# Fetching every fourth source tile early, and adding bias terms from PSUM, in a five-layer graph kernel

## The chip, the cores and the metric

The kernel runs on one core of a Trainium2 chip. The metric is device time in microseconds, the median of three runs; a separate profiled execution gives the trace. Lower is better.

## The reference, cut to what matters

There are 50,000 nodes of 128 float32 features and 25,000 edges (src, dst, one of 8 types, 128 edge features), sorted by dst. Two relational layers are followed by three convolutions:

```python
h  = relu(layernorm(x))
h1 = relu(h @ (SW1 + I) + segment_sum((h @ W1[type])[src], dst)) + b1
x2 = x + h1 @ SW2 + segment_sum((h1 @ W2[type])[src], dst) + b2
h  = relu(layernorm(x2)); h2 = h
for W, b, last in ((W0, b0, False), (W1, b1, False), (W2, b2, True)):
    agg = segment_sum(h[src] + edge, dst)
    r = (agg @ W + b) / sqrt(max(indegree, 1))
    h = r if last else relu(r + h)
out = x2 + h
```

All arithmetic is float32.

## The kernel before, in words

Nodes lie in 98 groups of 512, edges in 196 tiles of 128 (one edge per partition). Only nodes that receive an edge differ from the plain dense result, so each such node has a "slot", the position of its last edge. Five stages follow each other, with a barrier of all engines between them. In a stage each engine runs its own list of instructions, written out in a loop over steps t; the skews (T, SCAN, W, OUT and so on) say how many steps behind tile t an operation stands. Engines meet only at semaphores, and each engine works its list in order.

1. `dense_and_slots`. SP loads x and stores results, and VectorE, ScalarE and TensorE do the layer norm and the dense products for all nodes. Beside that, GpSimd runs its own list: 196 scatters ("puts", L613) write slot numbers into the table `row_of_node`; it waits until all have landed; then 165 gathers ("gets", L620, `EARLY_GETS`) read for each tile of edges the row of its source node into `state_idx`.
2. `relational_first`. For each tile GpSimd issues two gathers by indirect DMA: x[src] into a ring of 14 tiles (L693) and the pair of rows of the destination (L697). VectorE takes the statistics of x[src] (L758), ScalarE normalizes (L803), TensorE transposes (L842), multiplies by the typed weights (L834) and sums per destination (L828). GpSimd's second gather waits until tile n-14 has left the stage (`h_set`).
3. `relational_second`. For each tile GpSimd gathers the source rows (L923) by `state_idx`. During the first `LATE` = 31 tiles it also issues the 31 gets that stage 1 left over (L927), one behind each gather. VectorE turns the finished `state_idx` into `row_idx` and `slot_idx` once, at step `LATE` + 20.
4. `conv(3)`, `conv(4)`, `conv(5)`. For each tile GpSimd gathers h[src] into `state` (L1184 in the first, L1188 in the others); TensorE transposes the state and the edge features into one PSUM accumulation (L1299, L1301); VectorE runs a segmented scan along the edges (L1246); TensorE multiplies by the weights (L1308); VectorE scales by 1/sqrt(degree) and adds the residual (L1264). In `conv(5)` GpSimd also scatters each finished tile to the result (L1194), eight tiles behind its gather.

The bias terms of a convolution come in twice. ScalarE writes bias/sqrt(degree) of each tile into the SBUF ring `shift` (L1279), and VectorE adds seven tiles of it to the loaded residual in one instruction (L1254). In the first two convolutions VectorE also adds the bias, broadcast from SBUF, to seven tiles of `state` in place (L1271), and ScalarE applies a ReLU to that (L1287). Both adds read two tensors in SBUF.

PSUM holds four buffers for transposes and four for products (`PS` = 4), which are all eight banks, and the scan's output ring `agg_t` has four places too.

Of the kernel before, what the change touches and what calls it, by code (L numbers as in the profile page):

```python
# [24 lines left out]
P = 128  # L25
# [8 lines left out]
EARLY_GETS = 165  # L34
# [10 lines left out]
PS = 4  # L45
# [51 lines left out]
class Program:  # L97
# [24 lines left out]
    def build(self):  # L122
        nc = self.nc
        with ExitStack() as ctx:
# [27 lines left out]
            self.dense_and_slots()  # L152
            self.relational_first()
# [11 lines left out]
    def dense_and_slots(self):  # L165

        nc, ins = self.nc, self.ins
        with ExitStack() as ctx:
# [73 lines left out]
            slots_got = [sem(f"slots_got{i}") for i in range(RING)]  # L242
            ends_loaded, edges_loaded, rows_loaded, line_loaded, dense_loaded, rest_loaded = (
# [344 lines left out]
            def _(pool):  # L588
# [33 lines left out]
                for r in range(RING):  # L622
                    pool.wait_ge(slots_got[r], 16 * ((EARLY_GETS - 1 - r) // RING + 1))


    def relational_first(self):

        nc = self.nc
        with ExitStack() as ctx:
# [53 lines left out]

            def group(a, g, ring):

                return a[:, g % (ring // U) * U:(g % (ring // U) + 1) * U]

            @block.gpsimd
            def _(pool):
                for n in range(TILES):  # L690
                    r = n % RING
                    wait_for(pool, h0_set, n - RING + 1)
                    pool.indirect_dma_start(src_x[:, r, :], None, self.ins["x"][:, :],  # L693
                                            bass.IndirectOffsetOnAxis(ap=self.ends_idx[:, n, 0:1], axis=0)).then_inc(src_got[r], 16)
# [31 lines left out]
            def _(v):  # L726
# [6 lines left out]
                for t in range(TILES + DRAIN):  # L733
# [22 lines left out]
                    if m is not None:  # L756
                        v.wait_ge(src_got[m % RING], 16 * (m // RING) + 16)
                        nc.vector.bn_stats(stats[:, m % U, :], src_x[:, m % RING, :]).then_inc(stats_set, 1)  # L758
# [31 lines left out]
            def _(act):  # L790
                for t in range(TILES + DRAIN):
# [7 lines left out]
                    if n is not None:  # L799
                        b = n % RING  # L800
                        act.wait_ge(shift_set, n + 1)
                        wait_for(act, t_done, n - U + 1)
                        nc.scalar.activation(src_h[:, n % U, :], src_x[:, b, :], ACT.Relu, bias=shift[:, b:b + 1],  # L803
                                             scale=rstd[:, b:b + 1]).then_inc(h0_set, 1)
# [310 lines left out]
    def conv(self, layer):  # L1115
# [3 lines left out]
        with ExitStack() as ctx:  # L1119
# [5 lines left out]
            def sem(name):  # L1125
# [18 lines left out]
            t_done, agg_set, p_done, out_set, out_relu, local_set, local_relu, shift_set, res_set = (  # L1144
                sem("t_done"), sem("agg_set"), sem("p_done"), sem("out"),
                sem("out_relu"), sem("local"), sem("local_relu"), sem("shift"), sem("res_set"))
# [9 lines left out]
            T, SCAN, W, OUT = 3, 4, 6, 8  # L1156
# [7 lines left out]
            def half_at(t, skew):  # L1164

                n = at(t, skew)
                return n // U if n is not None and n % U == 0 else None

# [6 lines left out]
            def along(a, n):  # L1175

                return a if n % 2 == 0 else a[:, ::-1]
# [56 lines left out]
            def _(v):  # L1234
                for t in range(TILES + DRAIN):
                    n = at(t, SCAN)
                    if n is not None:
                        s, prev = n % PS, (n - 1) % PS
# [5 lines left out]
                        wait_for(v, p_done, n - PS + 1)  # L1244
                        wait_for(v, agg_set, n)
                        nc.vector.tensor_tensor_scan(along(agg_t[:, s, :], n), along(self.joins[:, n * P:(n + 1) * P], n),  # L1246
                                                     along(t_ps[s][:, 0:P], n), agg_t[:, prev, end:end + 1] if n else 0.0,
                                                     ALU.mult, ALU.add).then_inc(agg_set, 1)
                    g = half_at(t, FOLD)
                    if g is not None:  # L1250

                        v.wait_ge(res_loaded[g % 2], 16 * (g // 2) + 16)
                        v.wait_ge(shift_set, U * g + U)
                        nc.vector.tensor_tensor(half(res, g), half(res, g), half(shift, g), ALU.add).then_inc(res_set, 1)  # L1254
                    n = at(t, OUT)
                    if n is not None:
                        s, r = n % PS, n % RING
                        v.wait_ge(p_done, n + 1)
                        v.wait_ge(res_set, n // U + 1)
# [7 lines left out]
                    if g is not None and not last_layer:  # L1267

                        v.wait_ge(t_done, U * g + U)
                        own = state[:, U * g:U * g + U, :]  # L1270
# [3 lines left out]
            def _(act):  # L1274
                for t in range(TILES + DRAIN):
# [14 lines left out]
            def _(pe):  # L1290
                for t in range(TILES + DRAIN):
# [12 lines left out]
                    if n is not None:  # L1304
# [3 lines left out]
                        nc.tensor.matmul(p_ps[s][:, 0:P], agg_t[:, s, :], w[:, :], start=True, stop=True).then_inc(p_done, 1)  # L1308
# [56 lines left out]
```

## Time and profile before

| | |
|---|---|
| median of 3 runs | 2616.19 us (2615.59 to 2617.78) |
| profiled execution | 2612.5 us |
| span of its instructions | 2610.8 us |
| mean granted TensorE clock | 0.802 of full speed |
| busy: TensorE, VectorE, ScalarE, GpSimd | 1832.8, 1780.9, 1253.9, 1815.3 us |
| VectorE L1254, x84 | 89.7 us, 1068 ns each |
| VectorE L1271, x56 | 60.5 us, 1080 ns each |
| ScalarE L1279, x588 | 179.9 us, 387 ns each |
| GpSimd L693, x196 | 185.3 us, 945 ns each |

No engine is busy for more than 70% of the span, because the stages have different limits. Each stage has to be read by itself: which engine works without a gap in it, and what ends the waits of the others. For GpSimd an instruction's length and the distance between two starts both matter: between two of its DMA instructions lie about 0.30 us that the profile lists as idle, and this is the cost of issuing the next one, not a wait for anybody.

### The profile page before, as it was taken

What the parts mean: (1) busy time and instruction counts of PE and PEld (TensorE: products, weight loads), DVE (VectorE), ACT (ScalarE), POOL (GpSimd) and SP (SyncE); (2) the same over time, 40 slices, a digit from 0 to 9 for tenths busy, and PEclk for the clock granted to TensorE, in tenths of its full rate; (3) what the DMA queues carried; (4) which work ended last, traced back from release to release, by engine and by line L of the source; (5) the groups of instructions that cost most, each with busy time, mean ns of one, the idle gap of its engine ahead of it and who ended that gap; (6) DMA issues with size and microseconds to landing.
All of it is one profiled execution on the core that took longest, in us unless ns stands there. A gap on an engine that the chain in (4) does not pass through costs nothing. (4 is left out here: it accounts for less than half of the span.)

```text
span 2610.8 us, 42520 instructions
## 1 busy us (share of the span) xinstructions
PE 1832.8 (70%) x9807; PEld 1553.8 (60%) x9807; DVE 1780.9 (68%) x6794; ACT 1253.9 (48%) x3555; POOL 1815.3 (70%) x1778
## 2 busy tenths in 40 slices
PE   5888898288888897999999946665555544444443
PEld 5766776177777775888888845554555422323332
DVE  6999999177777775899999957665666633333332
ACT  6999999133343343777777734433434311010100
POOL 7777677777777775744444167776777677777777
PEclk9999999599999998999999966766676655555555
DMA  9999997255555554555555466664545422222221
GB/s 220 250 289 294 355 337 266 81 171 180 189 179 192 185 178 149 168 201 198 191 188 190 141 188 200 209 197 150 163 150 155 147 79 78 78 79 78 73 82 52
DMA packets 293032, 453.74 MB, mean 174 GB/s; under 512 B 49248, under 2 KB 187262, under 8 KB 292788
## 3 DMA queue, kind: packets, MB, share of 16 engines
q1 hardware_dynamic: 227778, 363.33, 43.6%
q0 software_dynamic: 59648, 85.12, 11.6%
q10 hardware_dynamic: 5362, 2.57, 0.4%
q8 instruction: 88, 1.44, 0.2%
q14 instruction: 156, 1.28, 0.2%
HBM read 275.70 MB, written 193.30 MB: 180 GB/s over the span
## 5 line engine op out<-in xcount | busy, mean ns | idle before, releaser
L1299 PE MATMUL c_t_ps<-ident,state 128*128 128x128 f32 x588 | 250.1, 425 | 553.1 <-DMA state<-h_table,slot_idx 433.9
L1246 DVE TENSOR_TENSOR_SCAN c_agg_t<-joins,c_agg_t,c_t_ps 128x128 f32<-128x128 uint8 x585 | 278.3, 476 | 521.1 <-PE c_t_ps L1301 516.4
L1188 POOL DMA_INDIRECT state<-h_table,slot_idx x392 | 420.3, 1072 | 139.5 <-issue 94.2
L1299 PEld LDWEIGHTS c_t_ps<-ident,state 128*128 128x128 f32 x588 | 113.4, 193 | 640.9 <-DMA state<-h_table,slot_idx 511.8
L834 PE MATMUL r_y_ps<-w,r_ht_masked 128*128 128x256 f32 x1568 | 392.5, 395 | 56.9 <-DVE r_msg L764 56.7
L1279 ACT ACTIVATE c_shift<-gb,isd_col 128x128 f32<-128x128 f32 x588 | 179.9, 387 | 444.1 <-DVE c_res L1254 435.3
L1102 PE MATMUL r_y_ps<-w,r_ht_masked 128*128 128x256 f32 x1568 | 373.0, 381 | 0.3 <-DVE r_msg L1009 0.3
L923 POOL DMA_INDIRECT r_src_p<-px_table,state_idx x196 | 200.5, 1023 | 228.6 <-PE r_t_ps L1112 189.3
L834 PEld LDWEIGHTS r_y_ps<-w,r_ht_masked 128*128 128x128 f32 x1568 | 295.4, 199 | 97.7 <-issue 63.1
L1308 PE MATMUL c_p_ps<-gw,c_agg_t 128*128 128x128 f32 x1176 | 343.0, 392 | 5.0 <-DVE c_out_h L1264 4.7
L1102 PEld LDWEIGHTS r_y_ps<-w,r_ht_masked 128*128 128x128 f32 x1568 | 284.4, 191 | 31.2 <-issue 0.4
L1308 PEld LDWEIGHTS c_p_ps<-gw,c_agg_t 128*128 128x128 f32 x1176 | 292.8, 306 | 10.7 <-DVE c_agg_t L1246 7.9
L1184 POOL DMA_INDIRECT state<-h_table,row_idx x196 | 208.3, 1063 | 111.8 <-POOLq L120 52.4
L1194 POOL DMA_INDIRECT result<-c_out_h,end_idx x196 | 211.9, 1081 | 60.1 <-issue 51.6
L613 POOL DMA_INDIRECT row_of_node<-slot_ids,end_idx x196 | 197.9, 1009 | 61.6 <-issue 41.8
L1301 PE MATMUL c_t_ps<-ident,c_edge 128*128 128x128 f32 x588 | 230.5, 392 | 0.0
L693 POOL DMA_INDIRECT r_src_x<-in_x,ends_idx x196 | 185.3, 945 | 63.3 <-issue 48.7
L697 POOL DMA_INDIRECT r_pair<-px_table,ends_idx x196 | 186.1, 949 | 59.7 <-issue 52.4
L620 POOL DMA_INDIRECT state_idx<-row_of_node,src_c x165 | 172.1, 1043 | 57.9 <-issue 49.4
L1264 DVE SCALAR_TENSOR_TENSOR c_out_h<-c_p_ps,isd_col,c_res 128x128 f32<-128x128 f32 x588 | 192.4, 328 | 0.4 <-PE c_p_ps L1308 0.2
L1284 ACT ACTIVATE c_out_h<-c_out_h 128x896 f32<-128x896 f32 x56 | 53.3, 951 | 288.2 <-DVE c_out_h L1264 288.2
L803 ACT ACTIVATE r_src_h<-r_src_x,r_shift,r_rstd 128x128 f32<-128x128 f32 x196 | 95.5, 487 | 169.2 <-DVE r_shift L768 169.2
(132 smaller groups left out, 4372.5 us busy)
## 6 DMA issues: line engine op xcount, KB each, us to landing
px_table<-x_ring SPq DMA_DIRECT2D x98, 512.0 KB, 10.9
c_edge<-in_edge SPq DMA_DIRECT2D x84, 448.0 KB
x_ring<-in_x SPq DMA_DIRECT2D x98, 256.0 KB
result<-res_ring SPq DMA_DIRECT2D x98, 256.0 KB
h_table<-h_ring SPq DMA_DIRECT2D x98, 256.0 KB
r_dst_bc<-dst_f SPq DMA_DIRECT2D x56, 448.0 KB, 7.3
r_pair_bc<-pairs SPq DMA_DIRECT2D x56, 448.0 KB
px_table<-r_pair SPq DMA_DIRECT2D x28, 896.0 KB, 4.7
```

The costliest lines, as they stand in the source:

```text
L613: pool.indirect_dma_start(self.row_of_node[:, :], bass.IndirectOffsetOnAxis(ap=self.end_idx[:, n:n + 1], axis=0), slot_ids[:, n:n + 1], No ...
L834: last = nc.tensor.matmul(y_ps[n % 2][:, 0:2 * P], ht_masked[:, n % U, q, :], self.w1[:, 2 * q:2 * q + 2, :].rearrange("c r o -> c (r o)") ...
L923: pool.indirect_dma_start(src_p[:, n % RING, :], None, half_rows, bass.IndirectOffsetOnAxis(ap=self.state_idx[:, n:n + 1], axis=0)).then_i ...
L1102: last = nc.tensor.matmul(y_ps[n % 2][:, 0:2 * P], ht_masked[:, n % U, q, :], self.w2[:, 2 * q:2 * q + 2, :].rearrange("c r o -> c (r o)") ...
L1184: pool.indirect_dma_start(state[:, n, :], None, source[:, :], bass.IndirectOffsetOnAxis(ap=idx[:, n:n + 1], axis=0)).then_inc(gathered[n % ...
L1188: pool.indirect_dma_start(state[:, n, :], None, source[:, :], bass.IndirectOffsetOnAxis(ap=idx[:, n:n + 1], axis=0), bounds_check=EP - 1, ...
L1194: pool.indirect_dma_start(self.out[:, :], bass.IndirectOffsetOnAxis(ap=self.end_idx[:, n:n + 1], axis=0), out_h[:, n % RING, :], None, bou ...
L1246: nc.vector.tensor_tensor_scan(along(agg_t[:, s, :], n), along(self.joins[:, n * P:(n + 1) * P], n), along(t_ps[s][:, 0:P], n), agg_t[:, p ...
L1264: nc.vector.scalar_tensor_tensor(out=out_h[:, r, :], in0=p_ps[s][:, 0:P], scalar=self.isd_col[:, n:n + 1], in1=res[:, r, :], op0=ALU.mult, ...
L1299: nc.tensor.matmul(t_ps[s][:, 0:P], state[:, n, :], self.ident[:, :], start=True, stop=False, is_transpose=True)
L1301: nc.tensor.matmul(t_ps[s][:, 0:P], edge[:, r, :], self.ident[:, :], start=False, stop=True, is_transpose=True).then_inc(t_done, 1)
L1308: nc.tensor.matmul(p_ps[s][:, 0:P], agg_t[:, s, :], w[:, :], start=True, stop=True).then_inc(p_done, 1)
```

## The change

In stage 1, GpSimd gathers x[src] of every fourth tile (0, 4, 8, ...), 49 gathers in all, into a new SBUF tensor `src_early`. They stand between the puts and the wait for the puts. `EARLY_GETS` falls from 165 to 108, so 57 gets move to stage 3, where `LATE` grows from 31 to 88. In stage 2 the first gather is left out for every fourth tile, and VectorE and ScalarE read that tile from `src_early`.

In the convolutions, ScalarE writes the bias term of a tile into one PSUM bank `shift_ps` of four places, and VectorE adds it to the residual in two pieces for a group of seven tiles (four and three) instead of one. ScalarE writes a tile only after the piece before has been added. The bias of the in-place add is copied once into another PSUM bank, `bias_ps`. To make room, `PS` falls from 4 to 3, and `agg_t` grows to seven places.

```diff
-EARLY_GETS = 165
+EARLY_GETS = 108
+AHEAD_TILES = 4
-PS = 4
+PS = 3
+PART = 4
...
                 pool.wait_ge(edges_loaded, 2 * 16)
+                for n in range(TILES // AHEAD_TILES):
+                    wait_for(pool, src_got[n % RING], 16 * (n // RING))
+                    pool.indirect_dma_start(self.src_early[:, n, :], None, ins["x"][:, :],
+                                            bass.IndirectOffsetOnAxis(ap=src_c[:, AHEAD_TILES * n:AHEAD_TILES * n + 1], axis=0)
+                                            ).then_inc(src_got[n % RING], 16)
                 for r in range(RING):
                     pool.wait_ge(slots_put[r], 16 * TURNS)
                 for n in range(EARLY_GETS):
...
+            def early(n):
+                return n % AHEAD_TILES == 0
+            def src_rows(n):
+                return self.src_early[:, n // AHEAD_TILES, :] if early(n) else src_x[:, n % RING, :]
...
-                    wait_for(pool, h0_set, n - RING + 1)
-                    pool.indirect_dma_start(src_x[:, r, :], None, self.ins["x"][:, :],
+                    if not early(n):
+                        wait_for(pool, h0_set, n - RING + 1)
+                        pool.indirect_dma_start(src_x[:, r, :], None, self.ins["x"][:, :],
...
-            shift = sb("shift", [P, RING, P])
-            agg_t = sb("agg_t", [P, PS, P])
+            agg_t = sb("agg_t", [P, U, P])
+            shift_ps = ctx.enter_context(nc.psum_tensor(f"c{layer}_shift_ps", [P, PART, P], F32))
+            bias_ps = ctx.enter_context(nc.psum_tensor(f"c{layer}_bias_ps", [P, 512], F32))
...
-                        wait_for(v, p_done, n - PS + 1)
+                        wait_for(v, p_done, n - U + 1)
...
-                    g = half_at(t, FOLD)
-                    if g is not None:
-                        v.wait_ge(res_loaded[g % 2], 16 * (g // 2) + 16)
-                        v.wait_ge(shift_set, U * g + U)
-                        nc.vector.tensor_tensor(half(res, g), half(res, g), half(shift, g), ALU.add).then_inc(res_set, 1)
+                    n = at(t, FOLD)
+                    if n is not None and n % U in (0, PART):
+                        r, size = n % RING, PART if n % U == 0 else U - PART
+                        v.wait_ge(res_loaded[n // U % 2], 16 * (n // RING) + 16)
+                        v.wait_ge(shift_set, n + size)
+                        nc.vector.tensor_tensor(res[:, r:r + size, :], res[:, r:r + size, :], shift_ps[:, 0:size, :],
+                                                ALU.add).then_inc(res_set, 1)
...
-                        nc.vector.tensor_tensor(own, own, bias[:, None, :].broadcast_to([P, U, P]), ALU.add).then_inc(local_set, 1)
+                        nc.vector.tensor_tensor(own, own, bias_ps[:, None, 0:P].broadcast_to([P, U, P]), ALU.add).then_inc(local_set, 1)
...
-                    n = at(t, 0)
+                    n = at(t, SHIFT)
                     if n is not None:
-                        wait_for(act, res_set, n // U - 1)
-                        nc.scalar.activation(shift[:, n % RING, :], bias[:, :], ACT.Copy,
+                        wait_for(act, res_set, part_of(n))
+                        nc.scalar.activation(shift_ps[:, n % U % PART, :], bias[:, :], ACT.Copy,
                                              scale=self.isd_col[:, n:n + 1]).then_inc(shift_set, 1)
```

Here `SHIFT` is 3, and `part_of(n)` is the running number of the piece that holds tile n (two per group).

## Rows read from the trace of the kernel before

**Rows 1.** Busy time by stretch: start, end, length, five engines, clock, DMA share, GB/s:

```profile
264.00:497.00 233.00, 168.86 (x1145) 136.94 (x1143) 189.31 (x926) 189.80 (x495) 172.09 (x165) 0.91 0.75 269
497.00:1009.00 512.00, 436.84 (x2160) 373.02 (x2160) 378.67 (x1570) 190.86 (x589) 371.36 (x392) 0.94 0.55 177
1509.00:1777.00 268.00, 161.10 (x769) 141.99 (x770) 179.40 (x435) 106.33 (x247) 208.26 (x196) 0.68 0.67 201
2077.00:2611.00 534.00, 214.88 (x784) 159.17 (x784) 169.60 (x420) 59.53 (x195) 411.98 (x392) 0.51 0.26 77
```

**Rows 2.** GpSimd's gathers and scatters by line: shortest, median, longest in ns; first and last start:

```profile
L613 POOL DMA_INDIRECT row_of_node<-slot_ids,end_idx x196: 966/972/1457, 6.6 to 262.9; - x196
L620 POOL DMA_INDIRECT state_idx<-row_of_node,src_c x165: 940/945/1438, 271.8 to 492.9; - x165
L697 POOL DMA_INDIRECT r_pair<-px_table,ends_idx x196: 942/946/1062, 499.1 to 987.3; - x196
L1184 POOL DMA_INDIRECT state<-h_table,row_idx x196: 940/944/1832, 1509.1 to 1775.8; - x196
L1188 POOL DMA_INDIRECT state<-h_table,slot_idx x196: 992/997/1872, 1787.5 to 2066.1; - x196
L1188 POOL DMA_INDIRECT state<-h_table,slot_idx x196: 992/1020/1368, 2077.0 to 2595.9; - x196
L1194 POOL DMA_INDIRECT result<-c_out_h,end_idx x196: 971/1005/1792, 2088.9 to 2607.5; - x196
```

**Rows 3.** Groups of GpSimd's instructions in the three convolutions: busy us, mean ns, idle before:

```profile
L1184 POOL DMA_INDIRECT state<-h_table,row_idx x196 | 208.3, 1063 | 111.8 <-POOLq L120 52.4 <-issue 43.0 <-PE c_t_ps L1301 16.5
L1188 POOL DMA_INDIRECT state<-h_table,slot_idx x196 | 220.2, 1123 | 70.2 <-issue 43.9 <-PE c_t_ps L1301 15.5 <-POOLq L120 10.7
L1188 POOL DMA_INDIRECT state<-h_table,slot_idx x196 | 200.1, 1021 | 69.3 <-issue 50.3 <-POOLq L120 9.9 <-DVE c_out_h L1264 5.2
L1194 POOL DMA_INDIRECT result<-c_out_h,end_idx x196 | 211.9, 1081 | 60.1 <-issue 51.6 <-DVE c_out_h L1264 6.9 <-DMA result<-c_out_h,end_idx 1.2
```

**Rows 4.** Who waited for whom at the end of the puts: total, times, longest:

```profile
POOL state_idx L620 <- DMA row_of_node<-slot_ids,end_idx: 7.9, 1, 7.9
```

**Rows 5.** Timeline across the first stage border: start, length, idle before in brackets:

```profile
499.80 0.36 DVE L728 TENSOR_SCALAR r_least_one<-count_ps 128x196 f32<-128x196 f32 x1 [39.33 <-PE count_ps L817]
```

**Rows 6.** Timeline of the first convolution, GpSimd and VectorE alone:

```profile
1645.07 1.07 DVE L1254 TENSOR_TENSOR c_res<-c_res,c_shift 128x896 f32<-128x896 f32 x1
1645.63 1.33 POOL L1184 DMA_INDIRECT state<-h_table,row_idx  x1 [0.31 <-PE c_t_ps L1301]
1646.95 1.08 DVE L1271 TENSOR_TENSOR state<-state,gb 128x896 f32<-128x896 f32 x1
1647.26 1.59 POOL L1184 DMA_INDIRECT state<-h_table,row_idx  x1 [0.30 <-PE c_t_ps L1301]
```

**Rows 7.** Timeline of the dense stage, one put and one add:

```profile
96.31 0.97 POOL L613 DMA_INDIRECT row_of_node<-slot_ids,end_idx  x1 [0.30 <-issue]
96.93 0.67 DVE L411 TENSOR_TENSOR x_ring<-p_ps,b 128x512 f32<-128x512 f32 x1
```

**Rows 8.** Timeline of TensorE in the first relational stage, two tiles in a row:

```profile
768.03 0.27 PE L842 MATMUL r_t_ps<-ident,r_src_h 128*128 128x128 f32 x1
770.09 0.27 PE L842 MATMUL r_t_ps<-ident,r_src_h 128*128 128x128 f32 x1
```

**Rows 9.** Timeline of TensorE in the second relational stage, tiles 4, 20, 28, 88, 192:

```profile
1027.55 0.42 PE L1111 MATMUL r_t_ps<-ident,r_src_p 128*128 128x128 f32 x1
1067.26 0.33 PE L1111 MATMUL r_t_ps<-ident,r_src_p 128*128 128x128 f32 x1 [1.65 <-DMA r_src_p<-px_table,state_idx]
1088.26 0.27 PE L1111 MATMUL r_t_ps<-ident,r_src_p 128*128 128x128 f32 x1
1232.40 0.27 PE L1111 MATMUL r_t_ps<-ident,r_src_p 128*128 128x128 f32 x1
1481.39 0.27 PE L1111 MATMUL r_t_ps<-ident,r_src_p 128*128 128x128 f32 x1
```

More of the change, by code:

```diff
@@ L151, in build @@
             self.join_col = sb("join_col", [P, TILES])
-            self.dense_and_slots()
-            self.relational_first()
+            with ExitStack() as first:
+                self.src_early = first.enter_context(nc.sbuf_tensor("src_early", [P, TILES // AHEAD_TILES, P], F32))
+                self.dense_and_slots()
+                self.relational_first()
             self.relational_second()
@@ L242, in dense_and_slots @@
             slots_got = [sem(f"slots_got{i}") for i in range(RING)]
+            src_got = [sem(f"early_got{i}") for i in range(RING)]
             ends_loaded, edges_loaded, rows_loaded, line_loaded, dense_loaded, rest_loaded = (
@@ L682, in at, with arrivals @@
                 return t - skew if 0 <= t - skew < TILES else None
+            def early(n):
+                return n % AHEAD_TILES == 0
+            def arrivals(n):
+                return len([m for m in range(n % RING, n + 1, RING) if not early(m)])
+            def src_rows(n):
+                return self.src_early[:, n // AHEAD_TILES, :] if early(n) else src_x[:, n % RING, :]
             def group(a, g, ring):
@@ L756, in _ @@
                     if m is not None:
-                        v.wait_ge(src_got[m % RING], 16 * (m // RING) + 16)
-                        nc.vector.bn_stats(stats[:, m % U, :], src_x[:, m % RING, :]).then_inc(stats_set, 1)
+                        if not early(m):
+                            v.wait_ge(src_got[m % RING], 16 * arrivals(m))
+                        nc.vector.bn_stats(stats[:, m % U, :], src_rows(m)).then_inc(stats_set, 1)
                     n = at(t, PICK)
@@ L802, in _ @@
                         wait_for(act, t_done, n - U + 1)
-                        nc.scalar.activation(src_h[:, n % U, :], src_x[:, b, :], ACT.Relu, bias=shift[:, b:b + 1],
+                        nc.scalar.activation(src_h[:, n % U, :], src_rows(n), ACT.Relu, bias=shift[:, b:b + 1],
                                              scale=rstd[:, b:b + 1]).then_inc(h0_set, 1)
@@ L1269, in _ @@
                         v.wait_ge(t_done, U * g + U)
+                        v.wait_ge(bias_kept, 1)
                         own = state[:, U * g:U * g + U, :]
-                        nc.vector.tensor_tensor(own, own, bias[:, None, :].broadcast_to([P, U, P]), ALU.add).then_inc(local_set, 1)
+                        nc.vector.tensor_tensor(own, own, bias_ps[:, None, 0:P].broadcast_to([P, U, P]), ALU.add).then_inc(local_set, 1)
             @block.scalar
             def _(act):
+                if not last_layer:
+                    nc.scalar.activation(bias_ps[:, 0:P], bias[:, :], ACT.Copy).then_inc(bias_kept, 1)
                 for t in range(TILES + DRAIN):
-                    n = at(t, 0)
+                    n = at(t, SHIFT)
                     if n is not None:
-                        wait_for(act, res_set, n // U - 1)
-                        nc.scalar.activation(shift[:, n % RING, :], bias[:, :], ACT.Copy,
+                        wait_for(act, res_set, part_of(n))
+                        nc.scalar.activation(shift_ps[:, n % U % PART, :], bias[:, :], ACT.Copy,
                                              scale=self.isd_col[:, n:n + 1]).then_inc(shift_set, 1)
@@ L1307, in _ @@
                         wait_for(pe, out_set, n - PS + 1)
-                        nc.tensor.matmul(p_ps[s][:, 0:P], agg_t[:, s, :], w[:, :], start=True, stop=True).then_inc(p_done, 1)
+                        nc.tensor.matmul(p_ps[s][:, 0:P], agg_t[:, n % U, :], w[:, :], start=True, stop=True).then_inc(p_done, 1)
 def program(nc, ins, out):
```

18 lines of the change are left out of this document (11 added, 7 removed).

## The prediction, written before the changed kernel was run

> **What bounds the kernel now.** I read the busy time by stretch first, because a share over the whole span hides that the stages have different limits [rows 1]. Then I read GpSimd's lines, its timeline and the waits, and asked in each stage whether the distance between two of its starts is more than the instruction and the 0.30 us of issue [rows 2 to 4].
>
> In the first relational stage GpSimd's 392 gathers start from 499.1 (the second of tile 0) to 987.3: 488.2 us over 390 steps, 1.252 us per gather and 2.504 per tile [rows 2]. A gather's median is 0.946, and with the issue gap that is 1.25, so GpSimd works without a pause and sets the pace. TensorE is busy 437 of 512 us there at a granted clock of 0.94 [rows 1]. Two tiles in a row start 2.06 us apart on it when it has everything [rows 8], so it can follow a faster GpSimd, but not much faster.
>
> The dense stage ends by GpSimd too: VectorE's first instruction of the next stage had been idle for 39.33 us [rows 5], so the other engines were done at 499.80 - 39.33 = 460.5, while the last get starts at 492.9 [rows 2].
>
> In the second relational stage TensorE sets the pace, except at its start. From tile 88 to tile 192 tiles start (1481.39 - 1232.40) / 104 = 2.394 us apart; from 4 to 28, where a get follows each gather, (1088.26 - 1027.55) / 24 = 2.530 [rows 9].
>
> The convolutions are GpSimd's again: first starts to last starts are 266.7, 278.6 and 530.5 us [rows 2], with busy time and issue gaps filling them [rows 3]. TensorE is busy 161 of 268 us in the first and 215 of 534 in the last, at clocks of 0.68 and 0.51 [rows 1]; it waits.
>
> **Stage 1: fewer instructions and one wait less.** Gets start 221.1 us over 164 steps apart, 1.348 each [rows 2]. From the end of the last put (262.9 + 0.97) to the end of the last get (492.9 + 0.94) 230.0 us pass, 7.9 of them the wait for the puts to land [rows 4]. The change has 49 gathers and 108 gets there, 157 x 1.348 = 211.6, and the gathers cover the wait: -18.4 us. The price of an x gather beside the dense work isn't in the trace. At stage 2's 1.252 per gather the step gives -23; if each is held up like the longest get (1.438 + 0.30) it gives +1. I take the get's 1.348, which is the same instruction beside the same VectorE work. What could be late next: GpSimd would end near 475.5, the others at 460.5. The 49 x 64 KB = 3.2 MB take 12 us at that stretch's 269 GB/s [rows 1]; pushed wholly in front of the dense loads they move 460.5 to 472.5, still under cover.
>
> **Stage 2: 49 gathers fewer.** 343 x 1.252 = 429.4 instead of 392 x 1.252 = 490.8: -61.3 us. The floor of TensorE is 196 x 2.06 = 404, VectorE is busy for 379 in the stretch [rows 1], and both lie under 429. But GpSimd's pace becomes 2.19 per tile, and TensorE's spare time falls from 0.44 to 0.13 us per tile, so it makes up more slowly for a gather that lands late. I take one tile, 2 us, of it as lost at the end: -59. The other end: one late landing in each group of seven tiles, of the size of TensorE's wait at tile 20 of the next stage (1.65 us, [rows 9]), never made up, gives 2.06 + 1.65 / 7 = 2.30 per tile, 450 us, -40. The three of four gathers that stay keep their order, and the second gather's wait for `h_set` stands where it stood. What is queued behind it is the next tile's first gather, which VectorE's statistics wait for.
>
> **Stage 3: 57 gets more.** GpSimd issues two instructions per tile for 88 tiles instead of 31. Each tile costs 2.530 instead of 2.394: 57 x 0.136 = +7.8 us. TensorE can't go below 2.394, so the lower end is 0; with stage 1's 1.348 for each of the two instructions a tile takes 2.70 and the step costs +17. I take the measured pace of this same stretch. VectorE's conversion of `state_idx` moves from step 51 to step 108, when the last get has been issued for 20 tiles: nothing.
>
> **The convolutions: adds that no longer hold up GpSimd.** In the timeline VectorE's L1254 runs from 1645.07 to 1646.14, and the gather that starts under it takes 1.33 us; L1271 runs from 1646.95 to 1648.03, and the gather under it takes 1.59 [rows 6]. The median is 0.944 [rows 2]. I count 113 gathers and scatters over 0.1 us too long in the three convolutions, and each lies over one of these two adds; one of each stands in the rows. Both adds read two tensors in SBUF. L411 in the dense stage is the same operation with one operand in PSUM: the put that it falls on takes 0.97, its usual time [rows 2, 7]. Of 154 puts and gets over an L411 alone none is long; of 107 over L425, the dense stage's add with both operands in SBUF, 65 are. After the change each of the two adds reads one tensor from PSUM.
>
> The price is busy time minus count times median [rows 2, 3]: 208.3 - 196 x 0.944 = 23.3 us; 220.2 - 196 x 0.997 = 24.8; in the last, gathers 200.1 - 196 x 1.020 = 0.2 and scatters 211.9 - 196 x 1.005 = 14.9. Together -63.2 us, all on GpSimd's unbroken chain. The ends are 0 (the operand makes no difference) and -63.2; L411 is the nearest row, so I take the second.
>
> What it adds: the residual add goes from 1.07 us to two pieces, four tiles at L411's 0.67 and three at about 0.54 (an estimate, by elements above L411's length), 0.15 us more per group, 4 us per convolution. VectorE is busy 179 of 268 us there [rows 1], so GpSimd's chain hides it; bare, it would be 12 us. ScalarE writes as many tiles as before and is busy 106 of 268. Its wait for the piece before holds up only its ReLUs, which wait for the same VectorE step anyway. The copy of the bias is one instruction while the first gather is in flight. Three buffers instead of four take one step of slack from TensorE; per tile it is busy 161.1 / 196 = 0.82 us and VectorE 0.92, and GpSimd needs 1.25, so they fit while they overlap.
>
> **Sum.** -18.4 - 59 + 7.8 - 63.2 = -132.8 us. The profiled execution's 2612.5 becomes 2479.7. The median of the runs stood 3.7 us above it (2616.2), so I forecast 2483 us, 5.1% faster.
>
> **Rivals.** *TensorE takes over in the first relational stage.* The 2.30 us per tile above: 2483 + 19 = 2502, and 2512 if stage 3 is at its dear end as well. For it: spare time of only 0.13 us. Against it: GpSimd may run up to 14 tiles ahead, which buffers late landings once TensorE lags. Chance 0.15.
>
> *The add blocks GpSimd wherever its operands lie.* Then what holds GpSimd up is the add's output in SBUF or its length, the 63.2 us stay, and the time is 2546. For it: all rows with a PSUM operand have it as the first input, and the change makes it the second. Against it: L411 writes 512 elements to SBUF and holds up nothing. Chance 0.06. The Trainium skill ("SBUF — State Buffer", section "Who interferes with whom") bears on this from both sides. It says that a VectorE instruction with two SBUF inputs contends with a GpSimd instruction that reads SBUF, and also that an earlier probe saw tensor_tensor not stalling DMA, which it infers from descriptor generation needing only the write interface. By the second statement the move to PSUM is worth nothing and this rival's time follows; the 113 long instructions and the timeline agree with the first.
>
> *Slower: with three buffers TensorE and VectorE take turns.* The product of tile n needs the output of tile n-3, which VectorE issues after the scan that needs the transpose just before it. If the two stop overlapping, a tile takes 0.82 + 0.92 = 1.74 us; over 195 steps that is 339, so the first two convolutions lengthen by 73 and 61 instead of shrinking, the third (2.71 per tile) doesn't notice, and the sum is -18.4 - 59 + 7.8 - 14.9 + 134 = +49, a median of 2665. It decides from where these two convolutions lose the 84.5 us won elsewhere, 0.22 per tile on 1.37 and 1.43. Against it: four buffers had spare room, and the loop has two steps for one round. Chance 0.03.
>
> **From these to the numbers.** My forecast has 0.74; 0.02 is left for a change that does nothing measurable, say if gains and an unseen cost cancel. The forecast's cheap ends (-23, -61, 0, -63) give 2469; the dear end of stage 3 and the bare 12 us of the split add together give 2505, stage 1's alone 2502. The range 2464 to 2520 adds the first rival and some room; it leaves out the other two and the last case. A measurement of this kernel can tell about 0.2%, 5 us, from no change. Faster: 0.74 + 0.15 + 0.06 = 0.95; same 0.02; slower 0.03.
>
> **What would show it.** Right: the last get ends near 475 with no wait for puts ahead of the first; the first relational stage's last gather starts some 61 us earlier after its first; TensorE's tiles 4 to 80 of the next stage come 2.53 apart; means of the gathers and scatters in the convolutions fall to their medians, 0.94, 1.00, 1.02 and 1.00 us. Wrong: gathers over 1.2 us under L1254 or L1271; GpSimd waiting for `h_set` or TensorE for VectorE in stage 2; GpSimd waiting for a transpose in a convolution.

## The result

The changed kernel takes 2483.86 us in the median of four runs (2480.54 to 2487.64), against 2616.8 for the kernel before. The ratio is 0.9493, 95% interval 0.9476 to 0.9509. I had forecast 2483. In a second comparison the ratio was 0.9499 (0.9481 to 0.9517).

Its profiled execution took 2480.5 us, with a span of 2478.8. Busy time by stretch shows where the time went (start and end, length, then busy time and count on TensorE, its weight loads, VectorE, ScalarE and GpSimd, then the granted clock, the DMA share, GB/s); it answers to [rows 1]:

```profile
264.00:482.00 218.00, 174.71 (x1174) 141.23 (x1172) 195.78 (x959) 195.88 (x510) 165.65 (x158) 0.95 0.87 312
482.00:933.00 451.00, 414.68 (x2160) 358.95 (x2160) 377.82 (x1570) 190.22 (x589) 324.30 (x343) 0.98 0.59 194
1440.00:1695.00 255.00, 167.19 (x784) 135.19 (x784) 186.93 (x476) 111.63 (x254) 184.77 (x196) 0.71 0.71 215
1961.00:2479.00 518.00, 217.44 (x784) 160.43 (x784) 171.29 (x448) 60.47 (x194) 396.21 (x392) 0.50 0.27 80
```

The end of the first stage, the first relational stage, the first and the last convolution are all shorter. GpSimd's busy time falls in the stage where gathers were taken out (371 to 324 us) and in the convolutions, where none was taken out (208 to 185 in the first). The lines behind that, with shortest, median and longest instruction in ns and the first and last start, answer to [rows 2]; first the 49 early gathers, then the gets, stage 2's second gather, the convolutions' gathers (one line each) and the scatters:

```profile
L624 POOL DMA_INDIRECT src_early<-in_x,src_c x49: 940/945/1394, 264.1 to 328.2; - x49
L631 POOL DMA_INDIRECT state_idx<-row_of_node,src_c x108: 940/944/1440, 329.4 to 476.1; - x108
L720 POOL DMA_INDIRECT r_pair<-px_table,ends_idx x196: 942/946/1020, 481.7 to 909.6; - x196
L1214 POOL DMA_INDIRECT state<-h_table,row_idx x196: 940/944/951, 1439.8 to 1683.2; - x196
L1218 POOL DMA_INDIRECT state<-h_table,slot_idx x196: 992/997/1012, 1695.1 to 1948.7; - x196
L1218 POOL DMA_INDIRECT state<-h_table,slot_idx x196: 991/1020/1028, 1960.8 to 2463.9; - x196
L1224 POOL DMA_INDIRECT result<-c_out_h,end_idx x196: 971/1005/1022, 1972.5 to 2475.5; - x196
```

The number to look at is the last of the three, the longest. In the convolutions it was 1832, 1872, 1368 and 1792 ns, now it is 951, 1012, 1028 and 1022, with the same medians. Not one gather or scatter is long any more.

The stages compare like this, each from GpSimd's first gather in it to its first in the next (the first stage from the start of the span, the convolutions to its end):

| stage | before | after | difference | forecast |
|---|---|---|---|---|
| dense and slots | 497.8 | 481.7 | -16.1 | -18.4 |
| first relational | 512.0 | 451.3 | -60.7 | -59 |
| second relational | 499.3 | 506.8 | +7.5 | +7.8 |
| convolutions | 1101.7 | 1039.0 | -62.7 | -63.2 |

### The profile page after: what moved, and what is told of

It reads as the page before. It is cut to its first block and busy times, and to the rows that moved or that the text cites. A ratio compares the mean times of both kernels' runs of the same rounds, so it can differ in the third digit from the quotient of the medians.

```text
span 2478.8 us, 42810 instructions
## 1 busy us (share of the span) xinstructions
PE 1826.1 (74%) x9807; PEld 1525.2 (62%) x9807; DVE 1784.0 (72%) x6878; ACT 1257.1 (51%) x3557; POOL 1749.8 (71%) x1778
## 5 line engine op out<-in xcount | busy, mean ns | idle before, releaser
L1314 ACT ACTIVATE c_shift_ps<-gb,isd_col 128x128 f32<-128x128 f32 x588 | 187.5, 357 | 698.0 <-DVE c_res L1285 695.4
L1218 POOL DMA_INDIRECT state<-h_table,slot_idx x392 | 395.0, 1008 | 140.8 <-issue 104.5
L858 PE MATMUL r_y_ps<-w,r_ht_masked 128*128 128x256 f32 x1568 | 374.5, 382 | 19.0 <-DVE r_msg L788 18.9
L1126 PE MATMUL r_y_ps<-w,r_ht_masked 128*128 128x256 f32 x1568 | 372.4, 381 | 0.0
L858 PEld LDWEIGHTS r_y_ps<-w,r_ht_masked 128*128 128x128 f32 x1568 | 284.4, 191 | 53.4 <-issue 22.6
L947 POOL DMA_INDIRECT r_src_p<-px_table,state_idx x196 | 198.4, 1012 | 167.9 <-PE r_t_ps L1136 118.2
L1343 PEld LDWEIGHTS c_p_ps<-gw,c_agg_t 128*128 128x128 f32 x1176 | 282.2, 295 | 51.9 <-DVE c_agg_t L1276 31.5
L1126 PEld LDWEIGHTS r_y_ps<-w,r_ht_masked 128*128 128x128 f32 x1568 | 284.3, 191 | 30.6
L1214 POOL DMA_INDIRECT state<-h_table,row_idx x196 | 185.0, 944 | 111.6 <-POOLq L122 52.1
L1224 POOL DMA_INDIRECT result<-c_out_h,end_idx x196 | 196.7, 1003 | 59.9 <-issue 50.1
L716 POOL DMA_INDIRECT r_src_x<-in_x,ends_idx x147 | 138.8, 945 | 44.8 <-issue 37.2
L504 ACT ACTIVATE h_ring<-x_ring,shift,rstd 128x128 f32<-128x128 f32 x392 | 164.9, 528 | 8.4 <-issue 7.5
L524 ACT ACTIVATE h_ring<-x_ring,shift,rstd 128x128 f32<-128x128 f32 x392 | 165.6, 538 | 0.0
L1064 DVE SCALAR_TENSOR_TENSOR r_ht_masked<-r_m_ps,b_col,r_pair_bc 128x512 f32<-128x512 f32 x196 | 140.9, 719 | 2.9 <-ACT r_m_ps L1090 2.9
## 6 DMA issues: line engine op xcount, KB each, us to landing
px_table<-x_ring SPq DMA_DIRECT2D x98, 512.0 KB, 11.5
```

The costliest lines, as they stand in the source:

```text
L858: last = nc.tensor.matmul(y_ps[n % 2][:, 0:2 * P], ht_masked[:, n % U, q, :], self.w1[:, 2 * q:2 * q + 2, :].rearrange("c r o -> c (r o)") ...
L947: pool.indirect_dma_start(src_p[:, n % RING, :], None, half_rows, bass.IndirectOffsetOnAxis(ap=self.state_idx[:, n:n + 1], axis=0)).then_i ...
L1126: last = nc.tensor.matmul(y_ps[n % 2][:, 0:2 * P], ht_masked[:, n % U, q, :], self.w2[:, 2 * q:2 * q + 2, :].rearrange("c r o -> c (r o)") ...
L1218: pool.indirect_dma_start(state[:, n, :], None, source[:, :], bass.IndirectOffsetOnAxis(ap=idx[:, n:n + 1], axis=0), bounds_check=EP - 1, ...
L1224: pool.indirect_dma_start(self.out[:, :], bass.IndirectOffsetOnAxis(ap=self.end_idx[:, n:n + 1], axis=0), out_h[:, n % RING, :], None, bou ...
L1314: nc.scalar.activation(shift_ps[:, n % U % PART, :], bias[:, :], ACT.Copy, scale=self.isd_col[:, n:n + 1]).then_inc(shift_set, 1)
```

## The experiments

All times are medians, and each ratio is to the kernel before in the same comparison (its medians were 2612 to 2617 us). Stage lengths are from each run's profiled execution, measured as in the table above.

### Each half alone

The kernel before with the changed `conv`, nothing else:

```diff
-PS = 4
+PS = 3
+PART = 4
...
+            shift_ps = ctx.enter_context(nc.psum_tensor(f"c{layer}_shift_ps", [P, PART, P], F32))
+            bias_ps = ctx.enter_context(nc.psum_tensor(f"c{layer}_bias_ps", [P, 512], F32))
...
```

> The three convolutions of the changed kernel in the kernel before, nothing else. Theory (an add with only one input in SBUF doesn't hold up GpSimd, and the two parts of the change are independent): the convolutions lose 63 us as in the changed kernel, 2617 - 63 = 2554 us, the first three stages stay at 2617's lengths, and no gather or scatter of a convolution is over 1.1 us. Rival (the gain of the convolutions needs the earlier stages' new timing): 2580 or more.

Measured: 2551.1 us, ratio 0.9769 (0.9752 to 0.9785). The convolutions take 1038.6 us, with no gather or scatter over 1.03, the stages before them 497.7, 513.1 and 501.3.

The changed kernel with the old `conv`:

```diff
-PS = 3
-PART = 4
+PS = 4
...
+            shift = sb("shift", [P, RING, P])
+            agg_t = sb("agg_t", [P, PS, P])
...
```

> The early gathers and the moved gets with the old convolutions. Theory: stages 1 to 3 move by -16, -61 and +8 us as in the changed kernel, 2617 - 69 = 2548 us, and the convolutions keep about 63 us of long gathers. Rival (part of the gain of the first stages was given by the convolutions or the other way round): more than 6 us away from 2548.

Measured: 2542.9 us, ratio 0.9736 (0.9718 to 0.9754). The stages take 484.7, 451.4, 507.5 and, for the convolutions, 1103.5 us. The two halves together would give 1 - 0.0231 - 0.0264 = 0.9505; the whole gave 0.9493. With intervals of some 0.0017 to either side on each, nothing speaks against their being independent, as expected.

### What makes a gather long

The changed kernel, only with its two bias buffers in SBUF:

```diff
-            shift_ps = ctx.enter_context(nc.psum_tensor(f"c{layer}_shift_ps", [P, PART, P], F32))
-            bias_ps = ctx.enter_context(nc.psum_tensor(f"c{layer}_bias_ps", [P, 512], F32))
+            shift_ps = sb("shift_sb", [P, PART, P])
+            bias_ps = sb("bias_sb", [P, P])
```

> The changed kernel with its two bias buffers of the same size in SBUF instead of PSUM; the two pieces, the three PSUM buffers and every wait stay. Theory (what holds up GpSimd is that both inputs of the add lie in SBUF): gathers and scatters of 1.2 to 1.9 us come back under the adds, three adds per group of seven tiles now, and the convolutions take 55 to 75 us more, 2539 to 2559 us. Rival (the shorter pieces, the larger scan ring or the new place of ScalarE's writes made the gain): 2484 us and no long gather.

Measured: 2514.4 us, ratio 0.9627 (0.9609 to 0.9645). Long gathers come back, so the rival falls; but the convolutions take 1069.7 us, which is only about half of what I expected to come back. GpSimd's groups in the convolutions (busy us, mean ns, idle before; L1218 is the second and the third convolution together), to be read beside [rows 3]:

```profile
L1214 POOL DMA_INDIRECT state<-h_table,row_idx x196 | 199.9, 1020 | 111.6 <-POOLq L122 52.2 <-issue 46.0 <-PE c_t_ps L1336 13.4
L1218 POOL DMA_INDIRECT state<-h_table,slot_idx x392 | 406.6, 1037 | 140.0 <-issue 103.9 <-POOLq L122 21.2 <-PE c_t_ps L1336 14.0
L1224 POOL DMA_INDIRECT result<-c_out_h,end_idx x196 | 201.6, 1028 | 59.9 <-issue 37.0 <-DVE c_out_h L1296 21.1 <-DMA result<-c_out_h,end_idx 1.2
```

With both buffers in PSUM the same three lines are busy for 185.0, 395.0 and 196.7 us. So the long ones cost 14.9 + 11.6 + 4.9 = 31.4 us. The scatters of the last convolution, which meet only the residual add, lose 4.9 us where they lost 15 before the change.

The timeline of the kernel before shows more, when one looks at which of the two began first:

```profile
1568.12 0.94 POOL L1184 DMA_INDIRECT state<-h_table,row_idx  x1 [0.30 <-PE c_t_ps L1301]
1568.23 1.06 DVE L1254 TENSOR_TENSOR c_res<-c_res,c_shift 128x896 f32<-128x896 f32 x1
1570.10 1.08 DVE L1271 TENSOR_TENSOR state<-state,gb 128x896 f32<-128x896 f32 x1
1570.62 1.38 POOL L1184 DMA_INDIRECT state<-h_table,row_idx  x1 [0.30 <-PE c_t_ps L1301]
```

The first gather begins at 1568.12, the add L1254 begins 0.11 us later and runs beside it for 0.83 us, and the gather takes its usual 0.94. The second gather begins at 1570.62 while L1271 has been running since 1570.10; it takes 1.38 and ends at 1572.00, 0.82 us after the add's end at 1571.18. In the first convolution 46 gathers began under one of the two adds. In 41 of them the add had 0.14 to 1.01 us left, and these ended 0.81 to 0.83 us after it; in [rows 6] it is 0.82 both times. The other five had under 0.1 us left and took their usual time. In 31 cases an add began inside a gather that no earlier add held up, and none of these gathers was longer than 0.95 us. (In one more both began at 1527.42, and the gather took its usual time.) So in this stage a gather is held up only by an add that runs already when it begins. It behaves as if it came to a point some 0.12 us behind its beginning (0.94 - 0.82), waited there for the add's end and then did the rest. The price is what is left of the add, less these 0.12 us. A shorter add has less left. It isn't less often running here, because the two pieces take 0.67 + 0.54 us in this run, together a little more than the 1.07 of the one add.

That can be tried by changing the length of the add, and with it the time at which ScalarE writes its input. The run above, with the residual add in one piece of seven tiles:

```diff
-PART = 4
+PART = 7
...
-            T, SCAN, SHIFT, W, OUT = 3, 4, 3, 6, 8
+            T, SCAN, SHIFT, W, OUT = 3, 4, 0, 6, 8
...
-                return 2 * (n // U) + (n % U >= PART)
+                return n // U
```

> The run with the bias buffers in SBUF, but with the residual add in one piece of seven tiles again instead of four and three. That run gave back only half of the convolutions' 63 us. Theory (a gather is held up only if the add already runs when it begins, and then until about 0.1 us behind the add's end, so what an add costs goes with the square of its length): the whole 55 to 63 us come back, 2537 to 2547 us against a kernel before of 2617, ratio 0.970 to 0.974, and the scatters of the third convolution lose about 15 us to long ones instead of 5. Rival (the other half was given by the buffers: three in PSUM, seven for the scan): as in the run with two pieces, ratio 0.963.

Measured: 2545.8 us, ratio 0.9733 (0.9717 to 0.9750). The same three groups:

```profile
L1214 POOL DMA_INDIRECT state<-h_table,row_idx x196 | 211.3, 1078 | 111.6 <-POOLq L122 52.1 <-issue 48.5 <-PE c_t_ps L1336 11.0
L1218 POOL DMA_INDIRECT state<-h_table,slot_idx x392 | 419.0, 1069 | 140.0 <-issue 96.9 <-POOLq L122 21.1 <-PE c_t_ps L1336 18.3
L1224 POOL DMA_INDIRECT result<-c_out_h,end_idx x196 | 211.7, 1080 | 59.9 <-issue 41.9 <-DVE c_out_h L1296 16.5 <-DMA result<-c_out_h,end_idx 1.2
```

Against both buffers in PSUM that is 26.3 + 24.0 + 15.0 = 65.3 us more. Some 3 us of it are not the adds': the medians are 2 to 3 ns longer in this profile (947 ns for 944 in the first line). By each line's own median the long ones cost 62.5 us, all of what the change had won and as much as before it. The three PSUM buffers and the scan's seven places were the same as in the run with two pieces; only the bias buffer has seven places instead of four, and ScalarE writes it earlier and waits once per group. So the input in PSUM makes the whole gain when it is there, and where it isn't, splitting the add gave half of it in these runs.

How the split saves that half is only in part explained. Counted by the add under which a gather began, the residual add costs 34.2 us in the kernel before, 10.3 in two pieces and 32.5 in one piece again; the in-place add costs 29.5, 21.1 and 30.8, though its own length is 1.08 us in all three. As many gathers and scatters began under the pieces as under the whole add before (75 and 73), but with 0.26 us left in the mean instead of 0.60. By the square of the length, which I had expected, two pieces would cost (0.67 x 0.67 + 0.54 x 0.54) / (1.07 x 1.07) = 0.65 of one add; they cost 0.30 of it. So it also counts at which moments the adds fall among the gathers, and no run here separates that from the length.

### Where the first half's 69 us come from

The change does two things ahead of the convolutions, and each was taken away alone. Without the early gathers:

```diff
-                for n in range(TILES // AHEAD_TILES):
+                for n in range(0):
...
-                return n % AHEAD_TILES == 0
+                return False
```

> The changed kernel without the 49 early gathers: stage 2 fetches every tile itself as before, the 57 gets stay in stage 3. Theory: GpSimd then ends stage 1's list near 419 us, the dense work (460 to 466 us) ends the stage, so stage 2 starts 28 to 33 us earlier than in the kernel before; stage 2 is as long as before (512 us), stage 3 is 7.5 us longer, the convolutions 63 us shorter: 2528 to 2533 us. Rival (GpSimd alone ends stage 1): 2489 us. Rival (stage 2 gains by TensorE's clock or by DMA traffic, not by the number of gathers): stage 2 well under 500 us.

Measured: 2532.9 us, ratio 0.9699 (0.9669 to 0.9728). The gets and the first gather of stage 2:

```profile
L631 POOL DMA_INDIRECT state_idx<-row_of_node,src_c x108: 940/945/1437, 271.9 to 420.1; - x108
L716 POOL DMA_INDIRECT r_src_x<-in_x,ends_idx x196: 940/944/1037, 471.6 to 959.2; - x196
```

GpSimd has its last get out at 420.1, and stage 2 still starts only at 471.6: the dense work ends the stage now. Stage 2 takes 511.4 us, as before the change. Of the 73 us by which GpSimd's list became shorter (493.9 to 421.0), 26 arrived.

With the early gathers, but all 165 gets in stage 1:

```diff
-EARLY_GETS = 108
+EARLY_GETS = 165
```

> The changed kernel with the 49 early gathers but with 165 gets in stage 1 and 31 in stage 3, as before. Theory (an early gather only moves 1.25 us of GpSimd from stage 2 to stage 1, and what wins is that the 57 gets go to stage 3 where TensorE hides them): GpSimd's list of stage 1 ends near 550 us, stage 2 starts 52 to 60 us later than in the kernel before and is 61 us shorter, stage 3 is as before, the convolutions 63 us shorter; 2545 to 2556 us against 2617, ratio 0.972 to 0.977, the same as the convolutions' part alone. Rival (the early gathers are worth their 61 us by themselves): ratio 0.953 or less.

Measured: 2544.1 us, ratio 0.9725 (0.9709 to 0.9742). The gets, and stage 2's second gather:

```profile
L631 POOL DMA_INDIRECT state_idx<-row_of_node,src_c x165: 941/947/1441, 330.3 to 547.9; - x165
L720 POOL DMA_INDIRECT r_pair<-px_table,ends_idx x196: 945/949/1057, 553.2 to 982.4; - x196
```

Stage 2 starts 55 us later than in the kernel before (553.2 against 497.8) and is 59.5 us shorter. An early gather by itself carries its 1.25 us from one stage in which GpSimd sets the end to another. I had expected no gain; the ratio is 0.0044 below that of the convolutions' half alone, about 12 us, of which the first two stages of this profile show 4. The covered wait for the puts (7.9 us before, [rows 4]) is the likeliest source; I didn't try it alone.

Against the convolutions' half alone (0.9769) the moved gets alone are thus worth 0.0070 or 18 us, the early gathers alone 12, and both together 0.0276 or 72, with some 6 to 9 us of uncertainty on each. The 57 gets that went to stage 3, where TensorE hides all but 0.13 us of each, made the free time; the early gathers filled it with work from a stage that GpSimd also limits.

### The slower rival, one step harder

Two PSUM buffers of each kind instead of three:

```diff
-PS = 3
+PS = 2
```

> The changed kernel with two PSUM buffers for transposes and two for products instead of three. Theory (TensorE and VectorE still overlap and GpSimd's 1.25 us per tile stays the longest): within 8 us of the changed kernel, ratio to the kernel before 0.949 to 0.952. Rival (my slower rival, one step harder: they take turns, 0.82 + 0.92 = 1.74 us per tile): the first two convolutions at 340 us each, about 160 us more, ratio 1.01.

Measured: 2487.4 us, ratio 0.9507 (0.9491 to 0.9523); the convolutions take 1041.3 us. The stretch of the first convolution:

```profile
1447.00:1704.00 257.00, 189.16 (x784) 145.09 (x784) 191.14 (x476) 112.15 (x255) 184.90 (x196) 0.62 0.70 213
```

TensorE is busy for 189 of 257 us instead of 167 of 255, at a clock of 0.62 instead of 0.71, and GpSimd for 184.90 instead of 184.77. It still works without a gap, so the fewer buffers cost next to nothing. The rival of engines that take turns was wrong by more than one step.

### A faster version

The dense stage has an add of the same kind, L425, and 65 of the puts and gets that fell on it were long. It can read the product from PSUM, with the two bias rows added up once:

```diff
+                    link(nc.vector.tensor_tensor(b2g[:, :], self.b2[:, :], self.gb[2][:, :], ALU.add))
...
-                        nc.vector.tensor_tensor(tiles(res[:, r2, :]), x2[:, r2, :, :], each(self.gb[2]), ALU.add).then_inc(res_set, 1)
+                        nc.vector.tensor_tensor(tiles(res[:, r2, :]), tiles(p2[(j - LN2) % 2][:, :]), each(b2g), ALU.add).then_inc(res_set, 1)
...
+                        wait_for(pe, res_set, g - 1)
```

> The changed kernel with one more add that reads only one input from SBUF: the dense stage's result add takes the product from PSUM and a sum of the two bias rows, made once; TensorE waits for that add too before it overwrites the product. The two bias rows are added in another order. Theory: no put or get of stage 1 is over 1.1 us, the puts end near 257 instead of 264, GpSimd's list near 453 instead of 477, and the dense work, at 466 to 470, ends the stage: 7 to 11 us faster than the changed kernel, ratio to the kernel before 0.945 to 0.947. Rival (the puts are long for another reason): stage 1 as in the changed kernel, ratio 0.949. Slower than the changed kernel if TensorE's longer wait for its product buffers makes the dense work longer than 477 us.

Measured: 2476.6 us (2464.6 to 2485.7), ratio 0.9482 (0.9458 to 0.9507). The puts, the gets and stage 2's second gather:

```profile
L622 POOL DMA_INDIRECT row_of_node<-slot_ids,end_idx x196: 966/972/1057, 6.6 to 255.8; - x196
L634 POOL DMA_INDIRECT state_idx<-row_of_node,src_c x108: 940/944/949, 318.4 to 452.0; - x108
L723 POOL DMA_INDIRECT r_pair<-px_table,ends_idx x196: 942/946/1029, 465.5 to 893.4; - x196
```

The longest put takes 1057 ns instead of 1457 [rows 2], the list ends near 453, as expected, and stage 2 starts at 465.5 instead of 481.7. But the four runs lay far apart, and the interval overlaps that of the changed kernel. So both were measured once more.

> The changed kernel itself, for a comparison on one chip with the next two. 2480 to 2488 us, ratio 0.949 to the kernel before; GpSimd's list of stage 1 ends near 477 us and sets the stage's end.

> The dense add from PSUM once more, with more rounds: its four runs lay 21 us apart, the changed kernel's 7. Theory (GpSimd's list now ends near 453 us, so the dense work with its DMA traffic ends stage 1, and that varies from run to run): 6 to 12 us faster than the changed kernel in the median, with the runs further apart than those. Rival (noise, no gain): the same median.

Measured: the changed kernel 2482.7 us (2482.1 to 2484.9), ratio 0.9499; with the dense add from PSUM 2475.2 us (2462.5 to 2480.2), ratio 0.9463 (0.9440 to 0.9486). That is 7.5 us in the median. The two intervals still touch, but each of its six runs was faster than each of the changed kernel's five. The wider spread is there again. The dense work ends this kernel's first stage, and its end does vary from one execution to the next (see stage 1 in the next section); that this alone makes the spread isn't shown.

Stage 1 can take more gathers then. On top of the dense add from PSUM:

```diff
-AHEAD_TILES = 4
+AHEAD_TILES = 3
+EARLY = 58
...
-AHEAD = 4
+AHEAD = 3
...
-                return n % AHEAD_TILES == 0
+                return n % AHEAD_TILES == 0 and n < EARLY * AHEAD_TILES
```

> The dense add from PSUM, and 58 early gathers instead of 49: every third tile up to tile 171. The x loads of the dense stage run three groups ahead instead of four, to make room in SBUF. Theory: nine gathers more fit into stage 1's slack (GpSimd's list ends near 464 us, the dense work at 460 to 470), stage 2 has 334 gathers, 334 x 1.252 = 418 instead of 429 us, while TensorE needs 2.06 x 196 = 404: 7 to 11 us faster than the kernel with the dense add alone, about 2464 us, ratio 0.942. Rival (TensorE's floor plus late landings already bind at 2.09 us per tile): stage 2 within 4 us of the one with 49. Slower if the shorter reach of the x loads makes the dense work longer.

Measured: 2458.4 us (2457.1 to 2467.8), ratio 0.9407 (0.9388 to 0.9426), faster than both kernels. The gets, stage 2's second gather and stage 3's first:

```profile
L635 POOL DMA_INDIRECT state_idx<-row_of_node,src_c x108: 940/944/952, 329.5 to 463.1; - x108
L724 POOL DMA_INDIRECT r_pair<-px_table,ends_idx x196: 942/946/1033, 481.1 to 897.9; - x196
L951 POOL DMA_INDIRECT r_src_p<-px_table,state_idx x196: 938/944/1870, 920.8 to 1374.1; - x196
```

The last get starts at 463.1, as expected, and stage 2 takes 920.8 - 481.1 = 439.7 us, 11.6 less than with 49 early gathers. This profile is of the run of 2467.8 us, in which the dense work ended stage 1 only at 481.

## Why the prediction was right, and which terms were off

**Stage 1.** Forecast -18.4, measured -16.1. The wait for the puts is gone: the first early gather starts at 264.1, right behind the last put. The 157 instructions start (476.1 - 264.1) / 156 = 1.359 us apart; I had taken 1.348, and the last get ends at 477.0 instead of 475.5. The cover held here. VectorE's first instruction of the next stage, in the changed kernel, in the run without early gathers and in the run with two PSUM buffers:

```profile
483.71 0.36 DVE L751 TENSOR_SCALAR r_least_one<-count_ps 128x196 f32<-128x196 f32 x1 [17.54 <-PE count_ps L841]
473.43 0.36 DVE L751 TENSOR_SCALAR r_least_one<-count_ps 128x196 f32<-128x196 f32 x1 [7.29 <-PE count_ps L841]
488.93 0.36 DVE L751 TENSOR_SCALAR r_least_one<-count_ps 128x196 f32<-128x196 f32 x1 [8.07 <-PE count_ps L841]
```

It had been idle since 483.71 - 17.54 = 466.2, where it had been 460.5 before [rows 5], and 11 us of cover are left. The 6 us are not shown to be the price of the early gathers' traffic: without any early gather the dense work ended at 473.43 - 7.29 = 466.1 too. It varies by itself. In the six profiles with this same first stage (two of the changed kernel, and the runs with the old `conv`, with the buffers in SBUF, with one piece, and with two PSUM buffers) it ended between 464.2 and 480.9, and GpSimd's list between 476.3 and 481.8. In the last of them, the third line, it was 480.9 against 481.8: the cover was down to 1 us. My 460.5 and the bound of 12 us on top of it came from one execution, so the cover was thinner than I forecast.

**Stage 2.** Forecast -59, measured -60.7, against -61.3 for GpSimd alone. Here a term was mis-sized: I took off 2 us for TensorE's lag at the end, and 0.6 is gone. GpSimd's 343 gathers start 1.251 us apart, no two of them more than 1.33. TensorE followed, as two waits of the stage show, that of TensorE for VectorE's messages and that of VectorE for gathered tiles (total us, times, longest), first in the kernel before, then after:

```profile
PE r_y_ps L834 <- DVE r_msg L764: 56.7, 31, 4.9
DVE r_stats L758 <- DMA r_src_x<-in_x,ends_idx: 92.0, 51, 5.3
PE r_y_ps L858 <- DVE r_msg L788: 18.9, 19, 1.8
DVE r_stats L782 <- DMA r_src_x<-in_x,ends_idx: 45.7, 37, 3.6
```

TensorE's wait for messages fell from 56.7 us in 31 waits to 18.9 in 19. It is busy for 415 of 451 us now, at a granted clock of 0.98 instead of 0.94. The rival in which it takes over, at 2.30 us per tile, didn't come; in the run with 58 early gathers, which asks for 2.09 over most of its tiles, tiles 10 to 160 start 2.10 us apart on TensorE.

**Stage 3.** Forecast +7.8, measured +7.5. TensorE's tiles 4, 80, 96 and 192:

```profile
949.88 0.34 PE L1135 MATMUL r_t_ps<-ident,r_src_p 128*128 128x128 f32 x1
1143.70 0.27 PE L1135 MATMUL r_t_ps<-ident,r_src_p 128*128 128x128 f32 x1
1182.07 0.27 PE L1135 MATMUL r_t_ps<-ident,r_src_p 128*128 128x128 f32 x1
1412.12 0.27 PE L1135 MATMUL r_t_ps<-ident,r_src_p 128*128 128x128 f32 x1
```

From 4 to 80 they come (1143.70 - 949.88) / 76 = 2.550 us apart, from 96 to 192 2.396. I had taken 2.530 for the first part from [rows 9], so this pace was a little worse than the row. At these two paces 57 gets cost 57 x 0.154 = 8.8 us; that the total lies nearer to the forecast than that is within what the stage varies by itself (499.3 us in the kernel before, 501.3 with the changed `conv` alone).

**Convolutions.** Forecast -63.2, measured -62.7. The in-place add and the gather under it, in the first convolution after the change:

```profile
1565.25 1.08 DVE L1304 TENSOR_TENSOR state<-state,c_bias_ps 128x896 f32<-128x896 f32 x1
1565.88 0.95 POOL L1214 DMA_INDIRECT state<-h_table,row_idx  x1 [0.31 <-issue]
```

The gather begins while the add has 0.45 us left and takes 0.95 us; before, it would have taken about 1.27. The residual add's pieces take 0.66 and 0.53 us on average, against my 0.67 and 0.54, and GpSimd's chain hides them.

**The sum.** Forecast -132.8 on the span, measured -132.0. That they agree so closely is in part luck: the four terms are off by +2.3, -1.7, -0.3 and +0.5 us, which cancel, and stage 2 began anywhere from 480.9 to 486.9 us in the six profiles with this same first stage.

**The rivals.** The one that the add blocks GpSimd wherever its operands lie is refuted twice, by this timeline and by the buffers back in SBUF. The Trainium skill ("SBUF — State Buffer", section "Who interferes with whom") says that a VectorE instruction with two SBUF inputs contends with a GpSimd instruction that reads SBUF. Both runs agree with that. The same section of the Trainium skill says that an earlier probe saw tensor_tensor not stalling a DMA. For GpSimd's indirect DMAs in this kernel the 62.5 us above contradict that.

What the prediction did not see is that it counts how much of the add is left: I priced the hold-up as a count of long instructions times what they lost, and took its cause to be the inputs alone. For the forecast that was enough, because all of it went. For the run with the buffers in SBUF it was wrong by a factor of two.

## What to carry to other kernels

When an engine works without a gap, look at the spread of its instructions' lengths, not only at its waits: busy time minus count times median was the whole gain of one half here, and no view of waits showed any of it. It is worth that only where the engine sets the pace: in the second relational stage the same count gives 15.7 us before and 13.4 after (L923 and L947), and TensorE sets the pace there. When work is moved out of a stage, ask what ends that stage next; moving the gets was worth some 18 us until there was other work to fill the gap, and together with that work some 70. And look for a stage in which another engine already sets the pace before moving work there: a get cost 1.36 us in stage 1 and 0.13 in stage 3.

## What the runs showed of the hardware that I had not expected

A VectorE add with both inputs in SBUF held up an indirect DMA of GpSimd here only if it was running when that instruction began. In the first convolution of the kernel before the gather then ended 0.81 to 0.83 us after the add, whatever was left of it (41 cases, with 0.14 to 1.01 us left). In the other two it was 0.87 to 0.89 us (75 gathers and scatters, whose usual length is 1.00 to 1.02 us). An add that began inside a gather held up nothing (31 cases in the first convolution).

It didn't work the other way round either. Of these 31 adds the longest took 1.08 us, against a mean of 1.07, so in this kernel a gather under way does not stop the add. The Trainium skill ("SBUF — State Buffer", section "SBUF: two separate sides") says that whichever of the two starts first gets the shared ports for its whole instruction and the other blocks. By that these 31 adds would have waited for the gather, and the measurement decides.
